# Mixture-of-experts routing reordered, logits made as products of eight columns, and LoRA tiles filled up to 128 rows

## The chip, the core and the metric

The kernel runs on one core of a Trainium2 chip. The core has a tensor engine (PE, with its weight loads shown apart as PEld), a vector engine (DVE), a scalar engine (ACT), a general engine (POOL) and an engine that issues DMAs (SP). The engines run beside each other and wait for each other by semaphores. The metric is the time of one execution on the device in microseconds (us), the median of several runs.

## What is computed

Four layers of a transformer act on x of 4 x 512 tokens by 512 features, each behind a layer norm and scaled by the tanh of a gate. First comes a product with a quantised context, then a ternary feed-forward block, then cross-attention with 16 heads, then a mixture of 8 experts of which each token uses two. The change touches the last two. The attention is as follows, and it is in its stage that the kernel also merges the experts' weights with their LoRA terms:

```python
q = rms_norm((hidden @ Wq).reshape(B, S, 16, 128)); k, v = ...      # 4 key heads
probs = softmax(einsum('bqhd,bkhd->bhqk', q, k) * scale)
out = einsum('bhqk,bkhd->bqhd', probs, v).reshape(B, S, 2048) @ Wo
```

The experts layer, on xf, the layer norm of the 2048 tokens:

```python
gate_delta = 2.0 * (gate_lora_B @ gate_lora_A)
router_logits = xf @ gate_weight.T + xf @ gate_delta.T              # 2048 x 8
probs = softmax(router_logits)
routing_weights, selected = top_k(probs, 2)
routing_weights = routing_weights / routing_weights.sum(-1, keepdims=True)
gup = xf @ gate_up_proj[e] + 2.0 * (xf @ gup_lora_A[e].T) @ gup_lora_B[e].T
gates, h = split(gup, 2); h = silu(gates) * h                       # 256 wide
out = h @ down_proj[e] + 2.0 * (h @ down_lora_A[e].T) @ down_lora_B[e].T
y = sum over the two selected experts of out * routing_weight
```

All numbers are float32. The kernel splits an operand into a high part (type float32r, one pass of the tensor engine) and a low remainder, and makes a product of three: high by high, high by low, low by high (`three_pass`, lines 101 to 105).

## The kernel before

The program has a stage for each layer, with a barrier between stages. Inside a stage every engine has a list of instructions that is written out by hand; the order of the Python calls is the order on that engine, and `wait_ge` on a semaphore is the only thing that holds it.

**Attention** (`stage_attention`, from line 1014) runs 16 rounds of (group of four heads, batch). A round has 16 steps, one for each head and tile of 128 queries. The tensor engine makes the query product `p_q`, sums of squares (line 1467, one column a product), scores `p_s`, transposes of the probabilities `p_t` (line 1503), values `p_o` and the output projection. In 12 of the 16 rounds a merge of expert weights rides along, four chunks a round, one with each head: SP loads a chunk `m_raw` of 128 x 512, the LoRA factors `m_a` (48 x 128, three split parts of rank 16) and `m_b` (48 x 512); PE makes the delta `p_t[0] <- m_a, m_b` in one product (line 1494); DVE adds it (`merge`, line 1407); POOL splits and SP stores it to `expert_weights`. That is 48 deltas.

**Routing and experts** (`stage_experts`, from line 1883) first routes the four batches of 512 tokens:

- DVE: `statistics(b)` (lines 115 to 120, bn_stats and aggregate), then `normalise(b)` (line 2113) into the buffer `m_xn`, which has two places for the four batches. For batches 2 and 3 it waits until the scatter of the batch before the last has landed. POOL makes the reciprocal deviation in between (`make_rstd`, lines 2010 and 2012).
- PE: `turn(b)`, 16 transposes of `m_xn` into `p_turn` (line 2188). ACT copies the high part `e_xt_hi` (line 2054), DVE the low part `e_xt_lo` (line 2120).
- PE: `tensor_logits`, 12 products of 512 columns with the gate matrix, filled up with zeros to 128 columns, as the resident operand (`g_hi`, `g_lo`). The logits then lie with the experts on partitions; ACT copies them (line 1676) and PE turns them with four small transposes (line 1681).
- DVE: `vector_shift` (lines 1709 to 1714, less the maximum), ACT the exponential, DVE `vector_choose` (top two, their one-hot places, running counts), PE `tensor_rank` (lines 1693 and 1695, prefix sums over the tokens), DVE `vector_rows` (lines 1766 to 1777, the row to which each token goes).
- POOL: `scatter(b)`, eight indirect DMAs (line 2019) that write the tokens to `expert_rows`, grouped by expert.

The order on DVE is shift b, low parts of b+1, choose b, statistics b+2, rows b, normalise b+2. POOL starts the stage with the load of three experts' weights, each waiting for the one before (line 2001), then the constants of the router, then `make_rstd(0)`.

After the last batch DVE makes a plan of at most 39 tiles of 128 rows (`vector_plan`), SP writes zero rows behind each expert's last token (line 1968), waits for all scatters and loads the first tiles; PE transposes them (line 2215) and the experts run. At the end POOL gathers the results into `e_got` (line 2042) and DVE adds them to x.

## Time and profile before

| | us |
|---|---|
| median of 3 runs (1868.32 to 1872.89) | 1872.52 |
| the profiled execution | 1871.71 |
| its span, from the first to the last instruction | 1870.0 |
| attention with merges, about | 585 to 1257 |
| attention without merges, about | 1257 to 1480 |
| routing, to the first transposes of an expert's full tile | 1488 to 1626 |
| experts, about | 1626 to 1819 |
| gathers and stores | 1819 to 1870 |

Over the span PE is busy for 1579.8 us (84%), DVE for 1174.5 (63%), ACT for 760.1 (41%) and POOL for 507.8 (27%). These shares are averages over stages with different limits, so each stage is read by itself. A busy time is the time in which at least one instruction of the engine was running; an idle time in brackets stands before an instruction, with what ended it. The granted clock is the share of 2.4 GHz that the tensor engine was given; 0.50 is its lower level of 1.2 GHz.

### The profile page before, as it was taken

Reading aid. Unit: us, or ns where it says so; the run is one execution under the profiler, and the core shown is the slowest. Engines: PE = TensorE matmul, PEld = TensorE weight load, DVE = VectorE, ACT = ScalarE, POOL = GpSimd, SP = SyncE. Lnnn points to the kernel's source line nnn. Section 1 sums busy time; section 2 is a strip of 40 time slices with the busy share of each in tenths; the row PEclk is TensorE's granted clock in tenths of the full one; section 3 lists DMA queues with packets and bytes.
Section 4 is the critical chain, followed back from the end, with each engine's and each line's share of the span. In section 5 each row is a group of like instructions: output and inputs, shape, how many; then the busy total and the mean of one; then the engine's idle time right before and its main releaser. Section 6 shows DMA issues by size and latency. Waiting matters only on the chain. (4 is left out here: it accounts for less than half of the span.)

```text
span 1870.0 us, 27745 instructions
## 1 busy us (share of the span) xinstructions
PE 1579.8 (84%) x8370; PEld 1318.4 (71%) x8370; DVE 1174.5 (63%) x2445; ACT 760.1 (41%) x1621; POOL 507.8 (27%) x436
## 2 busy tenths in 40 slices
PE   5586658999979999999999999999999732399980
PEld 4465546788757888888888888888888622388860
DVE  7677838544436777777777777777777543333325
ACT  3444334344435444444444444445555211133330
POOL 3668711311003222332223322232000023300006
PEclk9798888999988999999999999999999965699995
DMA  3233051300003321233221332211000151555718
GB/s 135 113 135 145 12 217 48 68 1 0 1 1 99 102 92 62 69 101 111 80 67 62 115 105 77 79 61 50 23 23 12 48 218 73 186 178 203 285 69 262
DMA packets 85319, 177.02 MB, mean 95 GB/s; under 512 B 9585, under 2 KB 28401, under 8 KB 82945
## 3 DMA queue, kind: packets, MB, share of 16 engines
q1 hardware_dynamic: 78976, 134.18, 21.3%
q0 software_dynamic: 6272, 41.95, 6.3%
q8 instruction: 39, 0.64, 0.1%
q14 instruction: 32, 0.25, 0.0%
HBM read 104.39 MB, written 71.70 MB: 94 GB/s over the span
## 5 line engine op out<-in xcount | busy, mean ns | idle before, releaser
L1311 ACT ACTIVATE prob<-p_s,a_bias,q_rs 128x512 f32<-128x512 f32 x256 | 198.9, 777 | 36.4 <-DVE a_bias L1374 36.2
L1319 ACT ACTIVATE pt_hi<-p_t 128x512 fp32r<-128x512 f32 x256 | 152.8, 597 | 67.0 <-PE p_t L1503 67.0
L1367 DVE TENSOR_REDUCE neg_max<-p_s 128x1 f32<-128x512 f32 x256 | 174.4, 681 | 1.7 <-PE p_s L105 1.7
L1388 DVE TENSOR_TENSOR pt_lo<-p_t,pt_hi 128x512 fp32r<-128x512 f32 x256 | 174.6, 682 | 0.8 <-ACT pt_hi L1319 0.8
L1226 POOL TENSOR_TENSOR q_rs<-q_ms,power 128x4 f32<-128x4 f32 x64 | 75.2, 1175 | 359.7 <-DVE q_ms L1362 359.7
L103 PE MATMUL p_o<-pt_hi,v_in 128*128 128x256 f32 x512 | 154.0, 301 | 0.1
L1503 PE MATMUL p_t<-ident,prob 128*128 128x128 f32 x1024 | 153.6, 273 | 0.5 <-DVE prob L1383 0.5
L105 PE MATMUL p_o<-pt_hi,v_in 128*128 128x256 f32 x512 | 143.2, 280 | 0.0
L104 PE MATMUL p_o<-pt_lo,v_in 128*128 128x256 f32 x512 | 142.6, 279 | 0.0
L1357 DVE SCALAR_TENSOR_TENSOR q_lo<-p_q,qw,q_hi 128x512 fp32r<-128x512 f32 x64 | 48.1, 751 | 149.6 <-ACT q_sq L1305 149.6
L1503 PEld LDWEIGHTS p_t<-ident,prob 128*128 128x128 f32 x1024 | 122.9, 141 | 19.2 <-DVE prob L1383 1.9
L1302 ACT ACTIVATE q_hi<-p_q,qw 128x512 fp32r<-128x512 f32 x64 | 44.1, 688 | 209.4 <-PE p_q L105 209.4
L1383 DVE TENSOR_SCALAR prob<-prob,a_inv 128x512 f32<-128x512 f32 x256 | 127.9, 500 | 0.0
L1401 DVE SCALAR_TENSOR_TENSOR x<-p_q,gates,x 128x512 f32 (+1 forms) x128 | 96.1, 751 | 34.2 <-PE p_q L105 31.7
L103 PE MATMUL p_s<-k_in,q_hi 128*128 (+1 forms) x256 | 117.4, 459 | 0.0
L975 PE MATMUL p_h<-xt_hi,w1q 128*128 128x512 f32 (+1 forms) x256 | 103.9, 406 | 10.8 <-DVE w1q L850 10.8
L987 PE MATMUL f_y<-w2q,h_hi 128*128 128x512 f32 x256 | 102.4, 400 | 8.6 <-DVE h_lo L875 8.6
L103 PE MATMUL p_q<-xt_hi,wq_hi 128*128 (+1 forms) x256 | 106.0, 414 | 3.1 <-DVE wq_lo L1350 3.1
L103 PE MATMUL p_q<-wo_hi,o_hi 128*128 128x512 f32 x256 | 102.1, 399 | 3.6 <-DVE x L1401 3.5
L1258 POOL CAST m_hi<-m_raw 128x512 fp32r<-128x512 f32 x48 | 29.3, 611 | 277.9 <-DVE m_raw L1407 277.9
L875 DVE TENSOR_TENSOR h_lo<-f_act,h_hi 128x512 fp32r<-128x512 f32 x64 | 49.0, 768 | 86.7 <-ACT h_hi L947 86.5
L105 PE MATMUL p_s<-k_in,q_lo 128*128 (+1 forms) x256 | 101.9, 398 | 0.0
(282 smaller groups left out, 4284.9 us busy)
## 6 DMA issues: line engine op xcount, KB each, us to landing
e_w<-expert_weights POOLq DMA_DIRECT2D x8, 3072.0 KB, 12.2
expert_weights<-m_hi SPq DMA_DIRECT2D x48, 256.0 KB, 2.1
expert_weights<-m_raw SPq DMA_DIRECT2D x48, 256.0 KB, 2.3
m_xn<-expert_rows SPq DMA_DIRECT2D x39, 256.0 KB, 3.0
expert_results<-e_y SPq DMA_DIRECT2D x39, 256.0 KB, 2.0
keys_split<-k_out SPq DMA_DIRECT2D x4, 2048.0 KB, 6.4
values_split<-v_out SPq DMA_DIRECT2D x4, 2048.0 KB, 11.2
k_in<-keys_split SPq DMA_DIRECT2D x16, 512.0 KB, 5.1
```

The costliest lines, as they stand in the source:

```text
L103: pe.matmul(out, lhs_hi, rhs_hi, start=start, stop=False)
L104: pe.matmul(out, lhs_hi, rhs_lo, start=False, stop=False)
L105: return pe.matmul(out, lhs_lo, rhs_hi, start=False, stop=stop)
L975: pe.matmul(p_h[f % 2][:, :], w, K.xt_hi[:, k, cols], start=k == 0, stop=False)
L987: pe.matmul(p_y[t][:, :], h_hi[:, f % 2, rows], w2q[:, f, :], start=f == 0, stop=False)
L1311: act.activation(prob[:, u % 4, :], p_s[u % 4][:, :], ACT.Exp, bias=bias[:, u:u + 1], scale=q_rs[:, u // TT % 2, u % TT:u % TT + 1], accum ...
L1319: act.activation(pt_hi[:, u // 2 % 2, :, (u % 2) * P:(u % 2 + 1) * P], p_t[u % 2][:, :].rearrange("p (t n) -> p t n", t=TT), ACT.Copy).the ...
L1367: dve.tensor_reduce(neg_max[:, u:u + 1], p_s[u % 4][:, :], AX.X, ALU.max, negate=True).then_inc(max_made.sem, 1)
L1383: dve.tensor_scalar(prob[:, u % 4, :], prob[:, u % 4, :], inv[:, u:u + 1], None, ALU.mult).then_inc(p_made.sem, 1)
L1388: dve.tensor_tensor(pt_lo[:, u // 2 % 2, :, (u % 2) * P:(u % 2 + 1) * P], p_t[u % 2][:, :].rearrange("p (t n) -> p t n", t=TT), f32(pt_hi[ ...
L1401: dve.scalar_tensor_tensor(xt, p_q[:, :], K.gates[:, 1:2], xt, ALU.mult, ALU.add).then_inc(y_added.sem, 1)
L1503: ins = pe.transpose(p_t[u % 2][:, t * P:(t + 1) * P], prob[:, u % 4, t * P:(t + 1) * P], K.ident[:, :])
```

## The change

It has three parts.

1. **LoRA tiles of full height.** `m_a` and `m_b` become 128 rows high. POOL fills them with zeros once at the start of attention, SP waits for that before its first chunk and loads the same 48 rows as before. The delta product then runs over 128 rows, of which 80 are zero.
2. **Logits.** The tokens (`xt_hi`, `xt_lo`) become the resident operand and the gate matrix (8 columns, no longer filled up) the moving one: for each of 4 token tiles and 4 feature tiles three products of 8 columns, 48 a batch. The logits come out with tokens on partitions, so that ACT's copy and the four small transposes fall away. They use two PSUM banks in turn, `e_r` and `e_ht`.
3. **Order and buffers of routing.** `m_xn` gets a place for each of the four batches, `mv` and `rstd` too; the gathers' buffer `got` becomes the second half of `m_xn`. `e_xt_hi` and `e_xt_lo` get two places. The waits of normalise for scatters go. DVE takes all statistics early, POOL makes all reciprocal deviations early and loads the weights of experts 1 and 2 only behind the scatters of batches 0 and 1. PE makes the logits of b+1 and the turn of b+2 ahead of the rank of b.

The diff, cut to its core:

```diff
-        m_a, m_b = sb("m_a", [3 * R, P], F32R), sb("m_b", [3 * R, D], F32R)
+        m_a, m_b = sb("m_a", [P, P], F32R), sb("m_b", [P, D], F32R)
...
+            sp.wait_ge(m_zeroed.sem, m_zeroed.at(1))
             load_chunk(0, 0, False)
...
             pool.memset(ones[:, :], 1.0).then_inc(ones_made.sem, 1)
+            pool.memset(f32(m_a[:, :]), 0.0).then_inc(m_zeroed.sem, 1)
+            pool.memset(f32(m_b[:, :]), 0.0).then_inc(m_zeroed.sem, 1)
...
-        self.g_hi, self.g_lo = sb("g_hi", [P, KT, P], F32R), sb("g_lo", [P, KT, P], F32R)
+        self.g_hi, self.g_lo = sb("g_hi", [P, KT, E], F32R), sb("g_lo", [P, KT, E], F32R)
...
-    def tensor_logits(self, pe, xt_hi, xt_lo):
+    def tensor_logits(self, pe, b, xt_hi, xt_lo):
         pe.wait_ge(self.gate_made.sem, self.gate_made.at(1))
-        for k in range(KT):
-            ins = three_pass(pe, self.bank[:, :], self.g_hi[:, k, :], self.g_lo[:, k, :],
-                             xt_hi[:, k, :], xt_lo[:, k, :], k == 0, k == KT - 1)
-        ins.then_inc(self.logits_made.sem, 1)
...
         for t in range(TT):
-            ins = pe.transpose(self.bank[:, t * E:(t + 1) * E], self.flat[:, t * P:(t + 1) * P],
-                               self.K.ident[0:E, 0:E])
+            cols = slice(t * P, (t + 1) * P)
+            for k in range(KT):
+                ins = three_pass(pe, self.banks[b % 2][:, t * E:(t + 1) * E], xt_hi[:, k, cols], xt_lo[:, k, cols],
+                                 self.g_hi[:, k, :], self.g_lo[:, k, :], k == 0, k == KT - 1)
         ins.then_inc(self.turned.sem, 1)
...
-        xt_hi, xt_lo = sb("e_xt_hi", [P, KT, S], F32R), sb("e_xt_lo", [P, KT, S], F32R)
-        xn = sb("m_xn", [P, 2, TT, D])
+        xt_hi, xt_lo = sb("e_xt_hi", [P, 2 * KT, S], F32R), sb("e_xt_lo", [P, 2 * KT, S], F32R)
+        xn = sb("m_xn", [P, B, TT, D])
...
-            for e in range(SLOTS):
-                load_weights(e)
+            load_weights(0)
             pool.memset(zeros, 0.0).then_inc(zeroed.sem, 1)
-            router.pool_constants(pool)
-            plan.pool_constants(pool)
...
             make_rstd(0)
-            make_rstd(1)
+            router.pool_constants(pool)
+            plan.pool_constants(pool)
+            for b in range(1, B):
+                make_rstd(b)
             for b in range(B):
                 scatter(b)
-                if b + 2 < B:
-                    make_rstd(b + 2)
+                if b + 1 < SLOTS:
+                    load_weights(b + 1)
...
-                if b >= 2:
-                    dve.wait_ge(turned.sem, turned.at(KT - 1, b - 2))
-                    dve.wait_ge(scattered[b % 2].sem, scattered[b % 2].at(2 * TT - 1))
...
             statistics(0)
+            statistics(1)
+            normalise(0)
             router.vector_gate(dve)
+            normalise(1)
             plan.vector_constants(dve)
-            normalise(0)
-            statistics(1)
             lo_of_x(0)
-            normalise(1)
+            for b in range(2, B):
+                statistics(b)
             for b in range(B):
                 router.vector_shift(dve, b)
                 if b + 1 < B:
                     lo_of_x(b + 1)
                 router.vector_choose(dve, b)
                 if b + 2 < B:
-                    statistics(b + 2)
+                    normalise(b + 2)
                 router.vector_rows(dve, b)
-                if b + 2 < B:
-                    normalise(b + 2)
...
+            logits(0)
+            turn(1)
             for b in range(B):
-                logits(b)
                 if b + 1 < B:
-                    turn(b + 1)
-                router.tensor_turn(pe, b)
+                    logits(b + 1)
+                if b + 2 < B:
+                    turn(b + 2)
                 router.tensor_rank(pe, b)
```

On PE, behind the logits of batch 0, there stood before (`e_t` and `e_h` are the transposes of `turn`, line 1681 the small transposes, lines 1693 and 1695 the rank):

```order
L105 MATMUL e_r<-e_xt_hi,g_lo 128x512
L2188 MATMUL e_t<-ident,m_xn 128x128 x8
L2188 MATMUL e_h<-ident,m_xn 128x128 x8
L1681 MATMUL e_r<-ident,r_logits_t 128x8 x4
L1693 MATMUL e_r<-r_both,r_before 128x32
L1695 MATMUL e_r<-r_earlier,r_ones 128x32
L103 MATMUL e_r<-e_xt_hi,g_hi 128x512
```

Now, at the rank of batch 0, which is the first in the program (`e_ht` holds the logits of batch 1, and lines 1683 and 1685 are the rank):

```order
L105 MATMUL e_ht<-g_hi,e_xt_lo 128x8
L2177 MATMUL e_t<-ident,m_xn 128x128 x8
L2177 MATMUL e_h<-ident,m_xn 128x128 x8
L1683 MATMUL e_r<-r_both,r_before 128x32
L1685 MATMUL e_r<-r_earlier,r_ones 128x32
L103 MATMUL e_r<-g_hi,e_xt_hi 128x8
```

The rank of batch 0 stood behind the turn of batch 1; now it stands behind the logits of batch 1 and the turn of batch 2.

On POOL, at the start of the stage, there stood before (`e_w` are the experts' weights, `m_veps` and `m_rstd` the reciprocal deviation):

```order
L2001 DMA e_w<-expert_weights 128x6144 x3
L2005 MEMSET e_y 128x512
L1631 MEMSET g_hi 128x512
L1632 MEMSET g_lo 128x512
L1633 MEMSET r_earlier 128x40
L1634 IOTA r_number_i 128x8
L1636 MEMSET r_ones 128x128
L1638 AFFINE_SELECT r_before<-r_ones 128x128
L1810 IOTA t_tile_i 128x39
L2010 TENSOR_TENSOR m_veps<-m_mv,ln_eps 128x4
L2012 TENSOR_TENSOR m_rstd<-m_veps,power 128x4
```

and now:

```order
L1991 DMA e_w<-expert_weights 128x6144
L1994 MEMSET e_y 128x512
L1997 TENSOR_TENSOR m_veps<-m_mv,ln_eps 128x4
L1999 TENSOR_TENSOR m_rstd<-m_veps,power 128x4
L1632 MEMSET r_earlier 128x40
L1633 IOTA r_number_i 128x8
L1635 MEMSET r_ones 128x128
L1637 AFFINE_SELECT r_before<-r_ones 128x128
L1800 IOTA t_tile_i 128x39
```

Two weight loads and two fills have left the head of the queue, and the first reciprocal deviation stands ahead of the constants.

On DVE, at the start of the stage, there stood before (`g_full` to `r_first_row` is the gate, `t_tile` and `t_lower` are constants of the plan):

```order
L115 BN_STATS m_stats<-x 128x6 x4
L120 BN_AGGR m_mv<-m_stats 128x2 x4
L1651 SCALAR_TENSOR_TENSOR g_full<-e_r,g_raw 128x32
L1656 CAST g_hi<-g_full 128x4x8
L1658 TENSOR_TENSOR g_lo<-g_full,g_hi 128x4x8
L1661 CAST r_number<-r_number_i 128x8
L1663 TENSOR_SCALAR r_first_row<-r_number 128x8
L1815 CAST t_tile<-t_tile_i 128x39
L1816 TENSOR_TENSOR t_lower<-r_number 128x64
L2113 TENSOR_SCALAR m_xn<-x,m_mv,m_rstd 128x512 x4
```

and now:

```order
L115 BN_STATS m_stats<-x 128x6 x4
L120 BN_AGGR m_mv<-m_stats 128x2 x4
L2101 TENSOR_SCALAR m_xn<-x,m_mv,m_rstd 128x512 x4
L1650 SCALAR_TENSOR_TENSOR g_full<-e_r,g_raw 128x32
L1655 CAST g_hi<-g_full 128x32
L1657 TENSOR_TENSOR g_lo<-g_full,g_hi 128x32
```

The first two of these rows are the statistics of batch 1, the same two for batch 0 stand just ahead of them; normalise of batch 0 stands directly behind both, ahead of the gate.

## Rows read from the trace of the kernel before

**Rows 1.** Busy times by stretch: engines' busy us (instructions), clock, DMA share, GB/s.

```profile
585.00:1257.00 672.00, 671.93 (x3974) 569.10 (x3972) 518.47 (x1219) 331.24 (x707) 197.46 (x187) 1.00 0.25 84
...
1488.40:1626.30 137.90, 39.80 (x158) 32.77 (x158) 53.53 (x224) 12.75 (x25) 40.16 (x51) 0.59 0.44 166
```

**Rows 2.** Timeline of POOL in attention: start, duration, engine, line, [idle before].

```profile
731.76 1.18 POOL L1226 TENSOR_TENSOR q_rs<-q_ms,power 128x4 f32<-128x4 f32 x1 [3.75 <-DVE q_ms L1362]
746.13 1.18 POOL L1226 TENSOR_TENSOR q_rs<-q_ms,power 128x4 f32<-128x4 f32 x1 [3.75 <-DVE q_ms L1362]
...
1387.96 1.18 POOL L1226 TENSOR_TENSOR q_rs<-q_ms,power 128x4 f32<-128x4 f32 x1 [12.57 <-DVE q_ms L1362]
1401.71 1.18 POOL L1226 TENSOR_TENSOR q_rs<-q_ms,power 128x4 f32<-128x4 f32 x1 [12.57 <-DVE q_ms L1362]
```

**Rows 3.** Timeline of PE just before a delta product.

```profile
738.11 0.40 PE L104 MATMUL p_s<-k_in,q_hi 128*128 x1
738.35 0.39 PE L105 MATMUL p_s<-k_in,q_lo 128*128 x1
```

**Rows 4.** Groups of weight loads, 583 to 1260 us: count, busy us, mean ns, idle before.

```profile
L105 PEld LDWEIGHTS p_o<-pt_hi,v_in 128*128 128x128 f32 x378 | 71.2, 188 | 0.0
...
L1494 PEld LDWEIGHTS p_t<-m_b,m_a 48*128 48x128 f32 x48 | 8.8, 183 | 17.4 <-issue 17.4
```

**Rows 5.** Waits in routing: who, for what, us in total, times, longest.

```profile
POOL e_w L2001 <- DMA e_w<-expert_weights: 19.8, 2, 10.0
...
DVE m_xn L2113 <- DMA expert_rows<-m_xn,rows: 24.3, 2, 12.2
```

**Rows 6.** Timeline of routing, all engines.

```profile
1488.55 2.47 DVE L115 BATCH_NORM_STATS2 m_stats<-x 128x6 f32<-128x512 f32 x4 [0.32 <-PEq L1020]
...
1514.42 1.92 DVE L2113 TENSOR_SCALAR m_xn<-x,m_mv,m_rstd 128x512 f32<-128x512 f32 x4 [0.69 <-POOL m_rstd L2012]
...
1516.39 1.97 PE L2188 MATMUL e_t<-ident,m_xn 128*128 128x128 f32 x8 [22.95 <-DVE m_xn L2113]
...
1521.85 0.47 PE L103 MATMUL e_r<-e_xt_hi,g_hi 128*128 128x512 f32 x1 [1.78 <-issue]
...
1527.01 0.19 DVE L1709 COPY r_logits<-e_r 128x32 f32<-128x32 f32 x1 [3.44 <-PE e_r L1681]
...
1528.77 1.28 DVE L2120 TENSOR_TENSOR e_xt_lo<-e_h,e_xt_hi 128x512 fp32r<-128x512 f32 x2
...
1532.62 0.63 PE L1693 MATMUL e_r<-r_both,r_before 128*128 128x32 f32 x2 [5.65 <-DVE r_earlier L1745]
...
1564.82 0.16 DVE L1766 TENSOR_TENSOR r_rank<-e_r,r_first_row 128x32 f32<-128x32 f32 x1
...
1565.52 0.17 DVE L1777 CAST rows<-r_row 128x8 uint32<-128x8 f32 x1
...
1567.33 0.96 POOL L2019 DMA_INDIRECT expert_rows<-m_xn,rows  x1 [0.30 <-issue]
...
1597.91 0.19 DVE L1714 TENSOR_TENSOR r_logits<-r_logits,r_max 128x32 f32<-128x32 f32 x1
...
1626.34 1.11 PE L2215 MATMUL e_t<-ident,m_xn 128*128 128x128 f32 x4 [0.49 <-DMA m_xn<-expert_rows]
```

**Rows 7.** Instructions of line 1467: ns shortest/median/longest, first and last start, forms.

```profile
L1467 PEld LDWEIGHTS p_q<-a_ones,q_sq x512: 187/192/334, 568.2 to 1456.2; 128*128 128x128 f32 x171
L1467 PE MATMUL p_q<-a_ones,q_sq x512: 163/250/353, 568.3 to 1456.2; 128*128 128x1 f32 x171
```

**Rows 8.** Timeline of PE: the sums of squares at either clock.

```profile
568.26 1.74 PE L1467 MATMUL p_q<-a_ones,q_sq 128*128 128x1 f32 x8 [2.31 <-DVE q_lo L1357]
...
1400.48 0.95 PE L1467 MATMUL p_q<-a_ones,q_sq 128*128 128x1 f32 x8
```

**Rows 9.** Busy times by stretch at the start of attention, columns as in rows 1.

```profile
568.20:571.70 3.50, 3.44 (x12) 3.10 (x13) 0.34 (x2) 0.32 (x1) 1.01 (x1) 0.52 1.00 313
...
575.10:578.60 3.50, 3.50 (x20) 2.87 (x19) 0.27 (x1) 1.17 (x3) 0.00 (x0) 0.99 0.00 0
```

More of the change, by code:

```diff
@@ L1124, in load_chunk @@
                 sp.dma_start(m_raw[:, j % 2, :], raw).then_inc(m_raw_in[j % 2].sem, 16)
-                sp.dma_start(f32(m_a[:, :]), lora_a[expert, :, col:col + P].rearrange(
+                sp.dma_start(f32(m_a[0:3 * R, :]), lora_a[expert, :, col:col + P].rearrange(
                     "a r n -> (a r) n")).then_inc(m_a_in.sem, 16)
                 if j % (2 if late else MC) == 0:
-                    sp.dma_start(f32(m_b[:, :]), lora_b[expert, :, b_col:b_col + D].rearrange(
+                    sp.dma_start(f32(m_b[0:3 * R, :]), lora_b[expert, :, b_col:b_col + D].rearrange(
                         "a r n -> (a r) n")).then_inc(m_b_in.sem, 16)
@@ L1692, in tensor_rank @@
         n = TT * E
-        pe.matmul(self.bank[:, n:2 * n], self.before[:, :], self.both[:, :, :].rearrange("p t e -> p (t e)"),
+        pe.matmul(self.banks[b % 2][:, n:2 * n], self.before[:, :], self.both[:, :, :].rearrange("p t e -> p (t e)"),
                   start=True, stop=False)
-        pe.matmul(self.bank[:, n:2 * n], self.ones[:, :],
+        pe.matmul(self.banks[b % 2][:, n:2 * n], self.ones[:, :],
                   self.earlier[:, 0:TT, :].rearrange("p t e -> p (t e)"),
@@ L1765, in vector_rows @@
         dve.wait_ge(self.ranked.sem, self.ranked.at(b if b < B - 1 else B))
-        dve.tensor_tensor(self.rank[:, :, :], self.bank[:, n:2 * n].rearrange("p (t e) -> p t e", t=TT),
+        dve.tensor_tensor(self.rank[:, :, :], self.banks[b % 2][:, n:2 * n].rearrange("p (t e) -> p t e", t=TT),
                           self.first[:, :].unsqueeze(1).to_broadcast([P, TT, E]),
@@ L1930, in stage_experts @@
         steps = Signal(K, "m_vector_steps")
-        scattered = [Signal(K, f"m_scattered{n}", per=2 * TT, unit=16, fresh=True) for n in range(2)]
+        scattered = [Signal(K, f"m_scattered{n}", unit=16, fresh=True) for n in range(2)]
         padded = Signal(K, "e_padded", unit=16)
@@ L1971, in _ @@
             for n in range(2):
-                sp.wait_ge(scattered[n].sem, scattered[n].at(2 * TT - 1, 1))
+                sp.wait_ge(scattered[n].sem, scattered[n].at(B * TT - 1))
             def load_x(i):
@@ L2051, in hi_of_x @@
                     act.wait_ge(turned.sem, turned.at(k, b))
-                    if b and k == 0:
-                        act.wait_ge(router.logits_made.sem, router.logits_made.at(b - 1))
-                    act.activation(xt_hi[:, k, :], p_turn[k][:, :], ACT.Copy).then_inc(xt_hi_made.sem, 1)
+                    if b >= 2 and k == 0:
+                        act.wait_ge(router.turned.sem, router.turned.at(b - 2))
+                    act.activation(xt_hi[:, b % 2 * KT + k, :], p_turn[k][:, :], ACT.Copy).then_inc(xt_hi_made.sem, 1)
             hi_of_x(0)
             for b in range(B):
-                router.scalar_logits(act, b)
                 if b + 1 < B:
```

67 lines of the change are left out of this document (31 added, 36 removed).

## The prediction

> **What bounds the kernel now.** I read the busy times by stretch first, then the waits, then the timeline of the two stretches that the change touches. In attention, from 585 to 1257 us, the tensor engine is busy for 671.93 of 672 us at a granted clock of 1.00, while DVE is busy for 518 [rows 1]. What the tensor engine is spared there, the stage is spared. In routing, from 1488.4 to 1626.3 us, no engine is busy for half the time: PE 39.8, DVE 53.5, POOL 40.2 of 137.9 us [rows 1]. That stretch is a chain of waits, and two of them are large: DVE stands 24.3 us before it normalises batches 2 and 3, because their row buffer is still being scattered, and POOL stands 19.8 us behind its own weight loads of 10 us each, with the constants and the first normalisation queued behind them [rows 5]. So DVE takes the statistics of batch 0 at 1488.55 and normalises it only at 1514.42 [rows 6]. The experts and the gathers behind 1626.34 wait for nothing that the change moves; I take them as they are.
>
> **Padded LoRA rows.** The delta product loads 48 rows. Its 48 loads have 17.4 us of idle time before them, 0.36 us each, put down to no releaser, while the 378 loads of 128 rows by p_o have none [rows 4]. The tempo says what it costs in all: one head takes 14.37 us with a delta (746.13 less 731.76) and 13.75 us without (1401.71 less 1387.96) [rows 2], 0.62 us more. A product of 512 columns follows another after 0.24 us (738.35 less 738.11) [rows 3], so a delta that flowed like the others would cost that, and 0.38 us is the price of its 48 rows. With 128 rows it is a load like all others: 48 times 0.38 is **18.2 us**. DVE's 518 of 672 us become 518 of 654, still short of a bound. The two zero fills stand ahead of POOL's first scale and SP's first chunk, both early and once; I cost them at nothing, since PE begins the stage with query products that need neither; if that cover were gone, each is bounded by POOL's step of 1.18 us [rows 2], 2.4 us in all. The 48 products keep their 512 columns.
>
> The Trainium skill, page "TensorE: Matmul & The Clock Gate", section "Part 3: Packing small matmuls — row/col tiling", says that a weight load overlaps a running product only where its row group differs. By that the full-height load would gain no overlap, and the sum would lose this whole term. The rows of p_o, full height and without idle time, speak against it here.
>
> **The start of routing.** POOL now issues one weight load, not three, before the constants, and DVE goes statistics 0, statistics 1, normalise 0. With some 3 us for each statistics (2.47 us and the aggregate) and 1.92 us for the four tiles [rows 6], normalising ends near 1496.5, against 1516.3 before; POOL's scale takes its little time under statistics 1. From the start of the first transposes to the first logits product it was 5.46 us (1521.85 less 1516.39) [rows 6]; DVE has the gate, normalise 1 and the constants in between, so I put the first logits at 1502.4. Gain so far about 19.5 us.
>
> **The logits.** Before, a batch takes 12 products of 512 columns, then a copy by ACT and four small transposes. Now it takes 48 products of 8 columns, each with a load of 128 by 128. Nothing in the trace has that shape; the nearest is the sum of squares of attention, 8 instructions of one column, each with its own 128 by 128 load: 1.74 us for eight at the low clock, 0.95 us at the high one [rows 8]. Less the tail of the last (0.35 and 0.25 us [rows 7]) that is 0.20 to 0.21 us from one to the next at 1.2 GHz and 0.10 to 0.11 us at 2.4 GHz; I use 0.21 and 0.11. So a batch costs **10.3 us** at the low clock and 5.5 us at the high one.
>
> Which clock? After an idle stretch PE starts at 1.2 GHz. At 568.26 it begins with those eight one-column products and goes on, without a gap, to products of 512 columns; the granted clock is 0.52 from 568.2 to 571.7 and 0.99 only from 575.1 [rows 9]. Dense small products did not bring the clock up, and routing has nothing else to offer between its transposes. I take 1.2 GHz throughout, with the high clock as the other bound.
>
> **The loop.** With own row buffers no scatter is waited for, so the 24.3 us go. What is late next is PE's own order: logits of batch b+1, the turn of b+2, then the rank of b. DVE needs that rank for the rows of b, then shifts b+1, then makes the low parts of b+2, for which PE's next logits wait. One round at 1.2 GHz: logits 10.3; 16 transposes 3.7 (twice the eight in 1.97 us, a little overlapped); rank 1.05 (0.63 and its second half); rows 0.9 (1564.82 to 1565.69); shift and low parts 3.05 (1527.01 to 1530.05) [rows 6]; and 0.2 for hand-overs: **19.2 us**. The choice of batch b and the normalising of b+2 run on DVE under PE's logits and cost nothing; at the high clock that cover is nearly gone. Statistics 2 and 3 lie under the first logits too.
>
> So: logits 0 from 1502.4 to 1512.7, turn 1 to 1516.4, low parts to 1517.8, logits 1 to 1528.1, turn 2, rank 0 and the row numbers of batch 0 to 1533.9, shift 1 and low parts 2 to 1537. Logits 2 begin at 1537.1, logits 3 at 1556.3 and end at 1566.6; rank 2 and its row numbers end at 1568.7, and the last step of shift 3 begins at 1569.2. Before, that step stood at 1597.91 and the experts' transposes at 1626.34 [rows 6], 28.4 us later; in between are the choice, the plan and SP's padding, which stay. The experts begin at **1597.6 instead of 1626.34: 28.7 us saved**.
>
> **POOL behind it.** A scatter call takes 1.26 us (0.96 and 0.30 idle [rows 6]), eight are 10.1 us a batch, well inside 19.2. Batch 2 is scattered from 1569 to 1579.5, batch 3 to 1589.6, 8 us before the experts begin, so SP's padding still ends last, if narrowly. Weight loads 1 and 2 stand between the scatters and delay an issue by under 1 us each; that their transfers delay scatters is a rival.
>
> **Sum.** The profiled execution took 1871.7 us around its span of 1870.0; the median of the runs is 1872.5, 0.04% off, which I neglect. 1871.7 less 18.2 less 28.7 is **1824.8 us**.
>
> **Rivals.**
> B, the logits run at the high clock: 5.5 us a batch, turns 1.9. The first row numbers are ready near 1520.7, and POOL becomes the bound: 32 calls of 1.26 us, two weight issues and a wait of 2 us for the rows of batch 1 end at 1565, some 8 us later the experts start: 1572, 54 us saved, **1799.5**. For it: 16 transposes stand just ahead of each logits group from batch 1 on and are steady work. Against it: the stretch at 568 us [rows 9]. Mixtures lie between. The Trainium skill, same page, section "LDWEIGHTS (loading the stationary operand)", has a load at its columns over 1.2, 107 ns for 128, with no word of the clock; by that all 192 products would go at the price of this rival's, and the sum at the low clock would be near 1805. The trace has 0.21 us at the low clock.
> C, the padding gains nothing, because the idle time before the delta is not made by its height but by something else in its place in the queue: **1843.0**. Against it: the same 0.36 us in all 48.
> D, a weight load of 10 us [rows 5] and the scatters share POOL's queue, and scatters issued behind a load are held until it has landed: about 3 us at batch 1, and scatter 2 begins at 1578 instead of 1569; the last one lands some 8 us late: **1833**. No row shows the two in flight together, so neither speaks.
> E, slower than before: the short products don't overlap their loads, as accumulation into the same eight columns holds each until the one before it has ended. A load of up to 0.334 and a product of up to 0.353 us [rows 7] make 0.69 us each, 33 us a batch, 22.7 more than I count, four times on the path: **1916**. It decides from 0.45 us a product on (46.9 us over 192 products, on top of 0.21). Against it: the sum of squares accumulates in pairs and flows.
>
> **How the numbers follow.** The forecast has 0.62, B 0.16, D 0.12, C 0.06, E 0.04. The range runs from 1802 to 1845: it takes in the forecast, C, D and the mixtures with B, and leaves out the full B and E. This kernel's measurement tells 0.3% (5.6 us) from no change. All cases but E are faster by more than that; I leave 0.02 for a mixture that comes out even: faster 0.94, same 0.02, slower 0.04.
>
> **What would show it.** In the changed profile a head with a delta should take 14.0 us, and the load before it have no idle time. Loads of the logits should stand 0.21 us apart under a granted clock near 0.5. The wait of the normalising for the scatter should be gone, that of POOL for weights too, and the first expert transposes should stand some 47 us earlier in all, with SP's padding, not a scatter, landing last. I would be wrong if PE's loads stood 0.11 or over 0.4 us apart, or if POOL's scatters ended after the padding.

## The result: 2.7% faster, and the profile after

| | before, us | changed, us |
|---|---|---|
| median of 4 runs | 1872.3 | 1820.8 (1819.6 to 1821.9) |
| the profiled execution, its span | 1871.71, 1870.0 | 1821.45, 1819.7 |
| attention, from SP's first load to the first statistics of routing | 928.7 | 911.2 |
| routing, from there to the first transposes of an expert's full tile | 137.8 | 102.6 |
| experts, from there to the last product's start | 189.6 | 190.1 |
| gathers and stores | 54.1 | 54.9 |

The ratio is 0.9729, with an interval of [0.9712, 0.9746]. The forecast was 1824.8, its range 1802 to 1845. The stages ahead of attention, which the change does not touch, ended 1.0 us later in the profiled execution of the changed kernel, so the four lines and this one add up to 17.5 + 35.2 - 0.5 - 0.8 - 1.0 = 50.4 us, against 50.3 between the spans.

**Attention.** Two heads with a delta on POOL, and the weight load of the delta, of the changed kernel (start, duration, engine, line, [idle before]; then count, busy us, mean ns, idle before):

```profile
728.70 1.18 POOL L1230 TENSOR_TENSOR q_rs<-q_ms,power 128x4 f32<-128x4 f32 x1 [3.56 <-DVE q_ms L1366]
742.70 1.18 POOL L1230 TENSOR_TENSOR q_rs<-q_ms,power 128x4 f32<-128x4 f32 x1 [3.55 <-DVE q_ms L1366]
...
L1498 PEld LDWEIGHTS p_t<-m_b,m_a 128*128 128x128 f32 x48 | 9.0, 188 | 2.2
```

A head with a delta takes 14.00 us instead of 14.37 [rows 2], and of the 17.4 us of idle time before the 48 loads 2.2 are left [rows 4].

**Routing.** The busy times of the stretch (busy us of PE, PEld, DVE, ACT, POOL with instructions, granted clock, DMA share, GB/s) and its timeline:

```profile
1472.10:1574.70 102.60, 57.87 (x286) 56.16 (x286) 53.34 (x224) 10.74 (x21) 39.93 (x49) 0.58 0.60 222
```

```profile
1472.09 2.47 DVE L115 BATCH_NORM_STATS2 m_stats<-x 128x6 f32<-128x512 f32 x4 [0.32 <-PEq L1020]
...
1480.11 1.97 PE L2177 MATMUL e_t<-ident,m_xn 128*128 128x128 f32 x8 [3.56 <-DVE m_xn L2101]
...
1485.55 0.24 PE L103 MATMUL e_r<-g_hi,e_xt_hi 128*128 128x8 f32 x1 [1.77 <-issue]
1485.65 0.25 PE L104 MATMUL e_r<-g_lo,e_xt_hi 128*128 128x8 f32 x1
...
1487.55 0.25 PE L103 MATMUL e_r<-g_hi,e_xt_hi 128*128 128x8 f32 x1
1487.66 0.34 PE L104 MATMUL e_r<-g_lo,e_xt_hi 128*128 128x8 f32 x1
1487.86 0.36 PE L105 MATMUL e_r<-g_hi,e_xt_lo 128*128 128x8 f32 x1
1488.08 0.35 PE L103 MATMUL e_r<-g_hi,e_xt_hi 128*128 128x8 f32 x1
...
1493.84 1.97 PE L2177 MATMUL e_t<-ident,m_xn 128*128 128x128 f32 x8
...
1512.64 1.12 POOL L2006 DMA_INDIRECT expert_rows<-m_xn,rows  x1 [19.78 <-DVE rows L1767]
...
1515.32 0.37 PE L103 MATMUL e_r<-g_hi,e_xt_hi 128*128 128x8 f32 x1 [3.94 <-DVE e_xt_lo L2109]
...
1525.58 1.97 PE L2177 MATMUL e_t<-ident,m_xn 128*128 128x128 f32 x8
...
1533.32 0.37 PE L103 MATMUL e_ht<-g_hi,e_xt_hi 128*128 128x8 f32 x1 [3.93 <-DVE e_xt_lo L2109]
...
1545.99 0.19 DVE L1704 TENSOR_TENSOR r_logits<-r_logits,r_max 128x32 f32<-128x32 f32 x1
...
1557.67 10.05 SPq L1958 DMA_DIRECT2D expert_rows<-e_y  x8
...
1564.90 0.96 POOL L2006 DMA_INDIRECT expert_rows<-m_xn,rows  x1 [0.30 <-issue]
...
1570.52 9.19 SPq L1968 DMA_DIRECT2D m_xn<-expert_rows  x9
...
1574.73 1.11 PE L2207 MATMUL e_t<-ident,m_xn 128*128 128x128 f32 x4 [0.46 <-DMA m_xn<-expert_rows]
```

Normalising now follows the statistics at once: the first transposes start 8.0 us behind the first statistics (1480.11 less 1472.09), against 27.8 before [rows 6]. The logits of batch 0 begin with products 0.11 us apart and go on, in the middle of the group, at 0.21; those of batch 2 are 0.21 apart from the first to the last, 10.26 us for 48. POOL's list of waits in this stretch no longer has one for weights, and DVE's none for scatters; both stood in [rows 5]. The last scatter is issued at 1564.9 and lands 3.8 us later, at 1568.7; the last of SP's zero rows, issued at 1567.4, land at 1569.8, and SP starts to load the first tiles at 1570.52.

The granted clock (the column ahead of the last two) of the logits of batches 0, 1, 2 and 3 of the changed kernel:

```profile
1485.50:1487.60 2.10, 2.05 (x19) 2.08 (x19) 2.10 (x4) 0.00 (x0) 0.00 (x0) 1.00 1.05 407
1487.70:1493.80 6.10, 6.10 (x30) 6.10 (x30) 3.36 (x13) 0.00 (x0) 2.41 (x4) 0.50 0.18 66
1498.90:1501.30 2.40, 2.38 (x22) 2.38 (x22) 2.13 (x20) 0.00 (x0) 0.00 (x0) 1.00 0.01 3
1501.50:1507.00 5.50, 5.50 (x27) 5.50 (x27) 2.49 (x7) 0.00 (x0) 0.00 (x0) 0.50 0.00 0
1515.30:1525.60 10.30, 10.28 (x49) 10.28 (x49) 5.12 (x29) 0.00 (x0) 6.70 (x7) 0.50 0.65 218
1533.30:1543.50 10.20, 10.18 (x48) 10.18 (x48) 3.23 (x25) 0.00 (x0) 6.22 (x7) 0.50 0.68 231
```

Batches 0 and 1 begin at 2.4 GHz, 1.8 and 1.4 us behind 16 transposes, and fall to 1.2 GHz while nothing but short products runs. Batches 2 and 3 begin behind a wait of 3.9 us and run at 1.2 GHz throughout.

### The profile page after: what moved, and what is told of

Same layout as the page of the kernel before. It is cut to its first block and busy times, and to the rows that moved or that the text cites. A ratio compares the mean times of both kernels' runs of the same rounds, so it can differ in the third digit from the quotient of the medians.

```text
span 1819.7 us, 27997 instructions
## 1 busy us (share of the span) xinstructions
PE 1579.9 (87%) x8498; PEld 1344.5 (74%) x8498; DVE 1175.0 (65%) x2445; ACT 758.1 (42%) x1617; POOL 508.7 (28%) x436
## 5 line engine op out<-in xcount | busy, mean ns | idle before, releaser
L103 PE MATMUL p_q<-wo_hi,o_hi 128*128 128x512 f32 x256 | 101.9, 398 | 3.6 <-DVE x L1405 3.5
L103 PE MATMUL p_q<-xt_hi,wq_hi 128*128 (+1 forms) x256 | 101.3, 396 | 3.1 <-DVE wq_lo L1354 3.1
## 6 DMA issues: line engine op xcount, KB each, us to landing
values_split<-v_out SPq DMA_DIRECT2D x4, 2048.0 KB, 11.2
```

The source lines that it names most:

```text
L103: pe.matmul(out, lhs_hi, rhs_hi, start=start, stop=False)
```

## Experiments

The theory: the padding takes away 0.37 us from each of 48 deltas and nothing else; the order and the buffers take away the waits for weights and for scatters; the short products are a cost, which the clock makes larger or smaller. The rivals: the parts need each other, the short logits carry a part of the gain, or POOL's queue with its weight loads is what counts. Each kernel ran four times or more; the kernel before ran beside them, with medians of 1871.8 to 1872.8.

### 1. The padding alone

```diff
 # the kernel before
-m_a, m_b = sb("m_a", [3 * R, P], F32R), sb("m_b", [3 * R, D], F32R)
+m_a, m_b = sb("m_a", [P, P], F32R), sb("m_b", [P, D], F32R)
+# zeroed once by POOL; SP waits for it before its first chunk
```

> The kernel before with the full-height LoRA tiles alone. My theory: what the padding gives does not hang on the other parts; a head with a delta takes 14.0 us instead of 14.37, the 48 loads of the delta lose their 17.4 us of idle time, routing and experts stay as they were: 1872.3 less 17.5 is 1854.8 us. Rival: the idle time went in the changed kernel for another reason than the height (where the loads and waits fall): then the time stays near 1872.

Measured: 1856.2 us, ratio 0.9908 [0.9891, 0.9924]. The 48 loads have 2.2 us of idle time, as in the changed kernel, and a head takes 14.00 us. The padding is worth some 17 us by itself.

### 2. The changed kernel without the padding

```diff
 # the changed kernel
-m_a, m_b = sb("m_a", [P, P], F32R), sb("m_b", [P, D], F32R)
+m_a, m_b = sb("m_a", [3 * R, P], F32R), sb("m_b", [3 * R, D], F32R)
 # no zeroing, no wait for it
```

> The changed kernel with the LoRA tiles back at 48 rows. My theory: the parts add up, so 17.5 us come back in attention and none in routing: 1820.8 plus 17.5 is 1838.3 us. Rival: routing gets back a part, because the attention's end and POOL's and SP's queues stand differently: 1830 or 1845.

Measured: 1839.9 us, 0.9819 [0.9803, 0.9836], 19.1 us above the changed kernel. The 17.4 us of idle time are back. The two experiments give 16.6 and 19.1 us around the forecast 18.2, so padding and routing add up within some 2 us. In the profiled execution of this one, routing up to SP's first tile load took 3.5 us longer than in the changed kernel's (101.9 us behind the first statistics instead of 98.4); 7 steps between its logits products were 0.11 us there, and 40 in the changed kernel's.

### 3. 64 rows instead of 128

```diff
 # the kernel before
-m_a, m_b = sb("m_a", [3 * R, P], F32R), sb("m_b", [3 * R, D], F32R)
+m_a, m_b = sb("m_a", [64, P], F32R), sb("m_b", [64, D], F32R)
+# zeroed and waited for as in 1
```

> The kernel before with LoRA tiles of 64 rows (16 of them zero) instead of 48. My theory: only a load of full height flows beside the products around it, so 64 rows keep the 0.36 us of idle time before each of the 48 loads and gain nothing: 1870 to 1874 us. Rival: what counts is not the full height but that 48 is no half or whole of it, and 64 rows gain what 128 do: 1855 to 1857.

Measured: 1874.2 us, 1.0007 [0.9998, 1.0017]. The weight load of the delta in this kernel (columns as above):

```profile
L1498 PEld LDWEIGHTS p_t<-m_b,m_a 64*128 64x128 f32 x48 | 8.8, 183 | 17.4 <-issue 17.4
```

It is the row of 48 rows [rows 4] over again. Half the height buys nothing; the full height takes the idle time away. Heights between 64 and 128 were not tried.

### 4. Wide logits in the changed kernel

```diff
-        for t in range(TT):
-            ...                     # 48 products of 8 columns into banks[b % 2]
+        for k in range(KT):
+            ins = three_pass(pe, self.wide[b % 2][:, :], self.g_hi[:, k, :], self.g_lo[:, k, :],
+                             xt_hi[:, k, :], xt_lo[:, k, :], k == 0, k == KT - 1)
+    # gate filled up to 128 columns, ACT's copy and four small transposes as before
```

> The changed kernel with the logits as they were before: 12 products of 512 columns with the padded gate as resident operand, ACT's copy and four small transposes (PE order: logits b+1, turn b+2, small transposes b+1, rank b); order, buffers and padding as in the changed kernel. My theory: the 48 short products are a cost on the path (8.1 to 10.3 us a batch against 5.2 or less and some 1.5 for copy and small transposes), so a round falls from 18 to some 14 us, the first row numbers come near 1505 instead of 1512, and POOL's 32 calls of 1.26 us become the bound: 10 to 19 us less, 1802 to 1811. Rival: the short products carry a part of the gain, since copy and small transposes were on the path: 1825 or more.

Measured: **1804.8 us**, 0.9633 [0.9617, 0.9649], 16.0 us below the changed kernel. Logits of batches 0 to 3 in this kernel (columns as above, with the granted clock ahead of the last two):

```profile
1483.60:1488.80 5.20, 5.20 (x12) 3.98 (x13) 4.91 (x12) 0.00 (x0) 1.21 (x2) 0.50 0.63 242
1494.50:1497.60 3.10, 3.05 (x12) 2.18 (x12) 2.73 (x23) 0.00 (x0) 0.00 (x0) 1.00 0.00 0
1508.20:1513.50 5.30, 5.29 (x12) 3.84 (x12) 4.85 (x29) 0.00 (x0) 4.05 (x5) 0.51 0.52 198
1520.60:1525.00 4.40, 4.39 (x12) 3.26 (x12) 3.22 (x25) 0.00 (x0) 3.48 (x4) 0.65 1.11 424
```

Twelve products take 3.1 us at 2.4 GHz and 5.2 to 5.3 us at 1.2 GHz, where the 48 short ones take 8.1 to 10.3 in the changed kernel; copy and small transposes do not outweigh that. In the profiled execution, which took 1809.2 us, SP's first tile load stands 10.4 us earlier behind the first statistics (88.0 us instead of 98.4). So the second part of the change is a loss inside a gain.

### 5. Short logits in the kernel before

```diff
 # the kernel before: the second part of the change, with one bank
-            for k in range(KT):     # 12 products of 512 columns
-            ...
+            for t in range(TT):
+                for k in range(KT):
+                    ins = three_pass(pe, self.bank[:, t * E:(t + 1) * E], xt_hi[:, k, cols], xt_lo[:, k, cols],
+                                     self.g_hi[:, k, :], self.g_lo[:, k, :], k == 0, k == KT - 1)
-                router.scalar_logits(act, b)
-                router.tensor_turn(pe, b)
```

> The kernel before with the 48 short products alone (no copy, no small transposes; order, two row buffers and 48-row LoRA tiles as before). My theory: each batch's logits get 3 to 5 us longer and lose some 1.5 us of copy and small transposes; through the two row buffers two batches stand on each chain, so the experts start 3 to 8 us later: 1875 to 1880. Rival: the short form saves the copy and transposes and is hidden otherwise: 1866 to 1870.

Measured: 1878.8 us, 1.0029 [1.0019, 1.0040], 6 us slower. Its first logits start at 1521.48 us and the turn behind them at 1530.10, 8.6 us for the 48; the other three groups take 10.2 us. The loss is smaller than in the new order. Why it is smaller was not tested; it is a loss all the same.

### 6. Normalising waits for the scatters again

```diff
 # the changed kernel
             def normalise(b):
                 dve.wait_ge(rstd_made.sem, rstd_made.at(b))
+                if b >= 2:
+                    for n in range(2):
+                        dve.wait_ge(scattered[n].sem, scattered[n].at((b - 1) * TT - 1))
 # DVE: rows b ahead of normalise b+2; PE: rank b ahead of turn b+2
```

> The changed kernel in which the normalising of batches 2 and 3 again waits until batches 0 and 1 are scattered (and so stands behind the row numbers on DVE, and the turn behind the rank on the tensor engine); the buffers stay four. My theory: the wait for scatters is what the own row buffers took away: scatter 0 lands 13 us after its row numbers, then come normalising, turn, low parts, so logits 2 begin some 18 us later, batch 3 likewise but beside it: 1837 to 1842 us. Rival: the rank, which now stands ahead of the turn, gives most of it back, and POOL is the bound: 1822 to 1830.

Measured: 1847.9 us, 0.9874 [0.9855, 0.9892], 27 us above the changed kernel. DVE's wait (total us, times, longest) and the first logits products of batches 2 and 3 in this kernel:

```profile
DVE m_xn L2104 <- DMA expert_rows<-m_xn,rows: 24.2, 2, 12.2
```

```profile
1530.66 0.37 PE L103 MATMUL e_r<-g_hi,e_xt_hi 128*128 128x8 f32 x1 [1.41 <-DVE e_xt_lo L2112]
...
1562.06 0.27 PE L103 MATMUL e_ht<-g_hi,e_xt_hi 128*128 128x8 f32 x1 [1.41 <-DVE e_xt_lo L2112]
```

The 24.3 us of [rows 5] are back to a tenth of a microsecond. My 18 us were too few because I had the second wait lie beside the first: from logits 2 to logits 3 it is 31.4 us here and 18.0 in the changed kernel, 13.4 more in one round, and two rounds of that are 27. From logits 1 to logits 2 it is 15.2 us more (31.6 instead of 16.4). The two waits stand in one chain.

### 7. All three weight loads in front again

```diff
 # the changed kernel
-            load_weights(0)
+            for e in range(SLOTS):
+                load_weights(e)
...
-                if b + 1 < SLOTS:
-                    load_weights(b + 1)
```

> The changed kernel with POOL loading the weights of experts 0, 1 and 2 at the start of the stage, each waiting for the one before, as in the kernel before. My theory: the constants and the first reciprocal deviation stand behind 20 us of weight loads, so the first transposes come some 19 us later and the whole routing with them, less the 1 us that the two issues cost between the scatters: 1838 to 1841 us. Rival D of the prediction turned round (the scatters are held by weight loads in POOL's queue): then the scatters get faster by what they lost, and the time is 1830 to 1835.

Measured: 1840.8 us, 0.9829 [0.9811, 0.9847], 20 us above the changed kernel. POOL's wait and the first transposes in this kernel:

```profile
POOL e_w L1991 <- DMA e_w<-expert_weights: 20.2, 2, 10.2
```

```profile
1497.66 1.97 PE L2176 MATMUL e_t<-ident,m_xn 128*128 128x128 f32 x8 [21.95 <-DVE m_xn L2100]
```

POOL waits 20.2 us again, and the first transposes stand 18.4 us later behind the first statistics (26.4 us instead of 8.0). The weight loads between the scatters of the changed kernel do make scatters land later. The load of expert 2 in the changed kernel, the first scatter behind it, and how long the load and the eight scatters of batch 2 took from issue to landing:

```profile
1540.47 0.57 POOL L1991 DMA_DIRECT2D e_w<-expert_weights  x1
1545.92 0.98 POOL L2006 DMA_INDIRECT expert_rows<-m_xn,rows  x1 [4.88 <-DVE rows L1767]
...
DMA to landing us min/median/max: 11.4/11.4/11.4
...
DMA to landing us min/median/max: 2.7/4.3/6.3
```

The load lands at 1551.8, and the first scatter, with the 6.3 us, at 1552.2. The scatters of batch 0, issued with no load under way, take 2.7 to 3.4 us. But the calls go on 1.26 us apart all the same, the last scatter of batch 2 takes 2.7 us again, and without loads between the scatters the kernel is 20 us slower and not faster: what they delay is not on the path to the experts.

### 8. The tensor engine's wait filled with products

```diff
 # the changed kernel
                 router.tensor_rank(pe, b)
+                if b + 2 < B:
+                    for n in range(14):     # nobody reads p_y[0] here
+                        pe.matmul(p_y[0][:, :], xt_hi[:, (b + 1) % 2 * KT, 0:P], xt_hi[:, (b + 1) % 2 * KT, :],
+                                  start=True, stop=True)
```

> The changed kernel with 14 products of 512 columns, whose results nobody reads, put on the tensor engine behind the rank of batches 0 and 1, where it waits some 3.9 us for DVE's low parts. My theory: the 48 logits products go 0.11 us apart at 2.4 GHz and 0.21 at 1.2 GHz, and the clock they meet depends on what the tensor engine did just before; with the wait filled, logits of batches 2 and 3 begin at a granted clock of 1.0 as those of batches 0 and 1 do, some 20 of their products go 0.11 us apart, and the two rounds get 2 us shorter each: 1816 to 1818 us. Rival: the loads' tempo is a thing of the short products themselves, or the added products run on into the logits' time: 1821 or up to 1826.

Measured: 1818.1 us, 0.9703 [0.9686, 0.9720]; by time alone this is not told apart from the changed kernel. The stretches of this kernel (logits 0; the fill; logits 2 in two parts; the first of logits 3) tell it:

```profile
1484.00:1494.20 10.20, 10.18 (x48) 10.20 (x48) 5.53 (x16) 0.00 (x0) 2.41 (x4) 0.50 0.34 128
1513.80:1517.40 3.60, 3.52 (x15) 2.60 (x15) 3.22 (x11) 0.34 (x2) 1.87 (x2) 0.97 0.15 58
1517.90:1520.70 2.80, 2.79 (x25) 2.79 (x26) 2.49 (x22) 0.00 (x0) 2.17 (x3) 1.00 0.49 187
1520.80:1525.50 4.70, 4.70 (x24) 4.70 (x23) 2.63 (x7) 0.00 (x0) 3.78 (x5) 0.50 0.56 214
1533.90:1537.80 3.90, 3.90 (x36) 3.90 (x36) 3.15 (x24) 0.00 (x0) 2.99 (x4) 1.00 0.95 363
```

Behind wide products the same short products start at 2.4 GHz: 26 of the 47 steps of logits 2 and 36 of those of logits 3 are 0.11 us, none in the changed kernel. The tempo goes with the clock and is not the short product's own. That the fill brought the clock up is likely, but one profiled execution does not show it: without a fill, logits 3 of experiment 6 and logits 2 of experiment 12 began at 2.4 GHz too. But logits 0 ran at 0.50 from the first product on in this execution, and so did logits 1: not one step of 0.11 us, where the profiled execution of the changed kernel had 19 and 21. Up to there the two kernels have the same instructions. Which clock the first two groups meet differs from one execution to the next, and here it took back 4 us of what the fill gave.

### 9. Zero rows on two queues, in the changed kernel

```diff
-            for e in range(E):
-                at = sp.value_load(plan.end_i[0:1, e:e + 1], ...)
-                sp.dma_start(rows[bass.ds(at, P), :], zeros).then_inc(padded.sem, 16)
+            pad_rows(sp, range(E // 2))
+            # ACT, behind the last exponential: pad_rows(act, range(E // 2, E))
```

> The changed kernel with the eight writes of zero rows shared between SP and ACT. My theory: there the last scatter is issued at 1565 to 1566 us and lands some 3 us later, the zero rows at about 1570; the writes end last by little, so that the split gains 1 us at most: 1819.5 to 1821. Rival: the writes are the bound by themselves and the split gains their half, 5 us: 1816.

Measured: 1821.6 us, 0.9725 [0.9699, 0.9750]: no change. In the changed kernel the last scatter lands 1.0 us ahead of the last zero rows (1568.7 and 1569.8), so that the split could give 1.0 us at most. Logits 0 and 1 of this execution run at 1.2 GHz as well:

```profile
1483.50:1493.70 10.20, 10.18 (x48) 10.20 (x48) 5.53 (x16) 0.00 (x0) 2.41 (x4) 0.50 0.32 122
1498.80:1509.00 10.20, 10.16 (x48) 10.16 (x48) 4.80 (x28) 0.00 (x0) 0.00 (x0) 0.50 0.00 1
```

### 10. Zero rows on two queues, with wide logits

```diff
 # the kernel of 4, with the edit of 9
+            pad_rows(sp, range(E // 2))
+            # ACT: pad_rows(act, range(E // 2, E))
```

> The kernel of the wide logits (the changed kernel with 12 products of 512 columns a batch) with the eight writes of zero rows behind the experts' last tokens shared between SP and ACT, four each. There SP's eight writes took 12.3 us and the first tiles were loaded 5.4 us behind them, while POOL's last scatter had been issued 9 us before. My theory: the writes end last, and half of them on another queue start the experts 4 to 5 us earlier: 1800 to 1801. Rival: the DMA engines are busy throughout these 12 us, and the writes end when the bytes are through, whoever issues them: 1803 to 1806.

Measured: 1806.4 us, 0.9637 [0.9620, 0.9655], no gain over 4. My theory fell; the time is 0.4 us above the rival's range. In the kernel of 4 SP's zero rows are issued from 1540.45 to 1552.7 us, beside scatters and a weight load:

```profile
1540.50:1552.70 12.20, 0.00 (x0) 0.00 (x0) 0.12 (x1) 0.00 (x0) 6.55 (x7) 0.50 1.03 413
```

The share of the DMA engines (ahead of the last column) is full. The profiled executions do not bear out the rival to the letter: the last zero rows land at 1557.4 in the kernel of 4 and at 1554.5 here, 2.2 us earlier behind the first statistics, but then the last scatter lands behind them, at 1555.2, and the first tiles are loaded 1.5 us earlier behind the first statistics (86.5 us instead of 88.0). The medians do not show even that.

### 11. An order for wide logits

```diff
 # the kernel of 10; PE:
                     logits(b + 1)
+                router.tensor_rank(pe, b)
+                if b + 1 < B:
+                    router.tensor_turn(pe, b + 1)
                 if b + 2 < B:
                     turn(b + 2)
-                if b + 1 < B:
-                    router.tensor_turn(pe, b + 1)
-                router.tensor_rank(pe, b)
 # DVE: normalise(2) ahead of the loop, normalise(3) behind choose 1
 # POOL:
+            load_weights(1)
             for b in range(B):
                 scatter(b)
-                if b + 1 < SLOTS:
-                    load_weights(b + 1)
+                if b == 0:
+                    load_weights(2)
```

> Wide logits, writes of zero rows on two queues, and a new order: normalising of batch 2 ahead of the loop, the rank of batch b directly behind the logits of b+1 and the turn of b+2 behind both, weights 1 and 2 loaded ahead of and behind the first scatter. My theory: the first row numbers come near 1499 instead of 1505 us, POOL's 32 calls (40.5 us) then set the end, and the DMA engines are less crowded when the last rows are written: experts start near 1549, 1790 to 1795 us. Rival: the rounds of DVE and the tensor engine stay at 12 us and longer, so POOL waits and the earlier start is lost: 1799 to 1804.

Measured: **1795.2 us**, 0.9587 [0.9571, 0.9604], 25.6 us below the changed kernel. POOL's first and last scatter, and its waits in routing, in this kernel:

```profile
1498.35 1.09 POOL L2027 DMA_INDIRECT expert_rows<-m_xn,rows  x1 [7.49 <-DVE rows L1785]
...
1538.61 0.96 POOL L2027 DMA_INDIRECT expert_rows<-m_xn,rows  x1 [0.30 <-issue]
```

```profile
POOL expert_rows L2027 <- issue: 9.1, 30, 0.3
POOL expert_rows L2027 <- DVE rows L1785: 7.5, 1, 7.5
```

The time is at the upper edge of what I expected. POOL waits for row numbers once, before the first scatter, and then issues 32 calls in a row, 41.2 us. Its calls are now the bound of routing, as rival B of the prediction had it for another reason: the last scatter lands at 1542.4, behind the last zero rows (1538.8), and SP loads the first tiles at 1543.2. The weight load of expert 2 is issued at 1508.61 and lands after 12.0 us; the scatter issued 0.9 us behind it takes 11.2 us, and lands as the load does. Calls go out 1.26 us apart meanwhile, and the scatter issued at 1527.2 takes 2.9 us again.

### 12. That order with the short logits

```diff
 # the kernel of 9; PE (DVE and POOL as in 11):
                     logits(b + 1)
+                router.tensor_rank(pe, b)
                 if b + 2 < B:
                     turn(b + 2)
-                router.tensor_rank(pe, b)
```

> The order of the fastest variant (zero rows on two queues, normalising of batch 2 ahead of the loop, rank directly behind the logits of the next batch, weights 1 and 2 loaded earlier), but with the 48 short products. My theory: at some 10 us of logits, 3.5 of turn, 1 of rank and 1.4 until the low parts are there, a round stays at 16 us, above POOL's 10.1 us, so the tensor engine still sets the pace and the new order alone gives little: 1816 to 1820 us, 21 to 25 above the same order with wide logits. Rival: the order is what made that variant fast, whatever the form of the logits: 1800 to 1810.

Measured: 1810.5 us (1808.0 to 1814.1), 0.9665 [0.9649, 0.9681], between the two expectations. In this kernel POOL waits between the batches:

```profile
1510.77 1.09 POOL L2009 DMA_INDIRECT expert_rows<-m_xn,rows  x1 [19.67 <-DVE rows L1767]
...
1525.18 0.98 POOL L2009 DMA_INDIRECT expert_rows<-m_xn,rows  x1 [3.62 <-DVE rows L1767]
...
1541.42 0.96 POOL L2009 DMA_INDIRECT expert_rows<-m_xn,rows  x1 [6.43 <-DVE rows L1767]
```

So POOL waits for row numbers with short logits, as I had it, and in this order they cost 15.3 us (1810.5 less 1795.2). The order itself gives 10.3 by the medians, more than my 1 to 5. I had the round at 16 us; it was 14.4 from batch 0 to batch 1 and 16.2 from batch 1 to batch 2. In the profiled execution, which took 1814.1 us, SP's first tile load stands only 2.1 us earlier behind the first statistics than in the changed kernel (96.3 us instead of 98.4). Where the rest of the 10.3 lies is not shown.

## Why the prediction was right, step by step

**Padding: forecast 18.2, measured 17.5 in the trace, 16.6 and 19.1 by experiments 1 and 2.** The term was taken from the tempo of the heads, and the head came out at the forecast 14.0 us. Rival C fell: the idle time goes with the full height alone. The Trainium skill, page "TensorE: Matmul & The Clock Gate", section "Part 3: Packing small matmuls — row/col tiling", says in its list of what overlaps that a load overlaps a running product only where its row group differs; the same section also lets a load into the background weight buffer go ahead of running products. By the list alone the trace does not agree, since the load of 128 rows flows beside products that use all rows too (2.2 us of idle time before 48), and those of 48 and 64 rows do not (17.4 us before 48, for either height). Why a partial height costs the 0.37 us is not shown.

**Start of routing: forecast 13.9 us from the first statistics to the first logits product, measured 13.5.** Experiment 7, with the loads in front, puts 18.4 us on this step in the trace and 20 on the whole kernel.

**Row buffers: forecast, the 24.3 us go and the order on PE is late next.** The wait is gone and PE waits 3.9 us a round for DVE's low parts behind the rank, as worked out. Experiment 6 gives 27 us for it in the new order.

**The loop: forecast 19.2 us a round, measured 18.0** from logits 2 to logits 3. The turn and the rank took 3.8 us instead of 4.75: the first eight transposes of the turn took 1.97 us, the second eight 1.68, at a granted clock of 0.60 over the 3.8 us. The rest lay in the stretch from the rank to the low parts, 3.9 us instead of 4.15.

**The end: forecast 28.4 us from the last step of shift 3 to the experts, measured 28.7.** SP's padding ends last, by about a microsecond (1569.8 and 1568.7), as forecast; experiment 9 agrees. But POOL is close: its calls for batches 2 and 3 follow each other without a wait for row numbers.

Together routing gave 35.2 us instead of 28.7: some 4 from the clock in batches 0 and 1, 1.9 from the rounds into batches 2 and 3, 0.4 from the start. Attention gave 0.7 less, experts and gathers took 1.3 us more and the stages ahead of attention 1.0, both of which I had at nothing, and the profiled execution ended at 1821.5, 3.3 us below the forecast. A part of the closeness of the sum is luck: routing gave 6.5 us more than forecast, and 3.0 us of misses elsewhere took it back in part.

**Rivals D and E.** D was right in what happens and wrong in its price. The first scatter of batch 2, issued while the load of expert 2 was under way, landed after 6.3 us, 0.4 us behind the load; that of batch 1 landed after 3.9 us, 0.5 us behind the load of expert 1. Whether the queue holds them or the DMA engines' time runs out (share 0.91 and 0.93 under these loads) is not shown. The calls were not held, scatter 2 began at 1545.92 with its row numbers, and the landings had caught up before the last batch: D's 8 us were not paid. E fell: short products do overlap their loads, 0.21 us apart with loads of 0.33.

**What the sum did not say.** It priced a batch of short logits at 10.3 us and did not set beside it what the same order would do with 5.2. The order and the buffers are worth some 50 us with wide logits (1872.5 less 17 less 1804.8); the short form gives 16 of them back. The forecast was right for the change as a whole and silent on the part that works against it.

## What to carry to other kernels

Price every part of a change by itself, also where the whole clearly gains: here one of three parts cost 16 us and was covered by the other two. Products of eight columns, each with its own weight load, followed each other no faster than products of one column did (0.21 us at 1.2 GHz); a few wide ones that compute sixteen times too much were 1.6 to 2.6 times as fast, batch by batch, and about twice at the same clock of 1.2 GHz. Where one load of an operand of partial height stands in a steady stream of full ones, try filling it up with zeros: here 48 such loads gave 17 us back, and half the height did not help.

## What was not expected of the hardware

- A load of 64 rows has the same idle time before it as one of 48 (17.4 us for 48 of them); I had that as the theory, and had not expected it to agree to the tenth.
- The same instructions meet 2.4 GHz in one execution and 1.2 GHz in another: 19 and 21 steps of 0.11 us in the first two logits groups of the changed kernel, none in those of experiments 8 and 9. In every group of every kernel the steps of 0.11 us stand at the beginning: a stream of eight columns never brought the clock back up. With wide products in the wait ahead of it the clock stood at 0.97, and it fell again within both groups of experiment 8 behind them.
- With all DMA engines busy (share 1.03 over 12.2 us, 413 GB/s), eight writes of 256 KB from two queues instead of one ended 2.2 us earlier in the profiled execution, and the kernel was no faster (1806.4 and 1804.8 us).
- A scatter issued while a weight load is under way lands about when the load does, however early it is issued: it takes 11.2 us from issue to landing in experiment 11, against a median of 2.7 in the kernel before, where no load runs beside the scatters. Over the loads of experts 1 and 2 in the changed kernel and in experiments 4 and 9 to 12, the first scatter issued under a load landed between 1.5 us ahead of it and 0.6 us behind it.
